# Projecting three half tiles over seven head pairs early in the last pair of a fused attention and feed-forward kernel

### What is the reference?

```python
def reference(x, Wq, Wk, Wv, Wp, weight, aux_weight1, aux_weight2, bias):   # x: 8 x 2048 x 1024, float32
    n = layernorm(x)
    q, k, v = (n @ Wq), (n @ Wk), (n @ Wv)          # 16 heads of 64
    attn = softmax(q @ k.T / 8)                     # per head
    x = x + n + concat_heads(attn @ v) @ Wp
    m = layernorm(x)
    return x + tanh(m @ weight @ aux_weight1 @ aux_weight2 + bias)
```

### What was edited?

Three halves of tiles, (4, 0), (4, 1) and (5, 0), get seven of their eight projection matmuls in the first chunks of pair 7, over pairs 0 to 6, with an addition of their own into the residual tile; their later unit keeps one matmul. The statistics of a tile's layer norm are put behind the other work of the step (`soon`) instead of into the unit. Pair 6 does its four foldings first and the projections of pair 7 after them, so its guards move later. The quarters of the first two feed-forward matrices are loaded one by one in pair 0, the first quarter of each aside, and the quarters of Wp once a chunk. Where attention ends, `finish()` runs before the late thunks.

```diff
+        early = {}
+
+        def wp_mms(t, fh, b, ks):
+            for k in ks:
                 ins = TE.matmul(bank[b], ao_k[:, k, 128 * t:128 * (t + 1)],
-                                C_k[:, k, 512 * fh:512 * (fh + 1)], start=(k == 0), stop=(k == NK - 1))
-                if k < NK - 1:
+                                C_k[:, k, 512 * fh:512 * (fh + 1)], start=(k == ks[0]), stop=(k == ks[-1]))
+                if k != ks[-1]:
                     yield 1
             mm = s_te.inc(ins)
-            need(VE, mm, x1_in[t])
+            need(VE, mm, x1_in[t], early.get((t, fh)))
             xh = x1_tile(t)[:, 512 * fh:512 * (fh + 1)]
             wp_add[(t, fh)] = bank_free[b] = s_ve.inc(VE.tensor_add(xh, xh, bank[b]))
+
+        def unit_wp_early(t, fh):
+            b = next_bank()
+            need(TE, *fold["wp_in"], aoT_in[(NP - 2, (128 * t) // QC)])
+            yield from wp_mms(t, fh, b, range(NP - 1))
+            early[(t, fh)] = wp_add[(t, fh)]
+
+        def unit_wp(t, fh):
+            b = next_bank()
+            need(TE, *fold["wp_in"], aoT_in[(NP - 1, (128 * t) // QC)])
+            yield from wp_mms(t, fh, b, range(NP - 1, NP) if (t, fh) in early else range(NP))
+            if stage["tail"]:
+                x1_stats(t, fh)
+            else:
+                soon.append(lambda: x1_stats(t, fh))
+
+        def x1_stats(t, fh):
             need(VE, wp_add[(t, fh)])
             st = st6[t % 4]
-            m = s_ve.inc(VE.bn_stats(st[:, 6 * fh:6 * (fh + 1)], xh))
+            m = s_ve.inc(VE.bn_stats(st[:, 6 * fh:6 * (fh + 1)], x1_tile(t)[:, 512 * fh:512 * (fh + 1)]))
...
-        A_in = load_big(bufA, d_A, "w1t")
-        B_in = load_big(bufB, d_B, "w2")
+        A_in, B_in = [], []
+        for i in range(4):
+            for got, dst, sems, wn in ((A_in, bufA, d_A, "w1t"), (B_in, bufB, d_B, "w2")):
+                if i == 0:
+                    got.append(load_quarter(dst, sems, wn, i, []))
+                else:
+                    quarters.append(lambda t, got=got, dst=dst, sems=sems, wn=wn, i=i: got.append(
+                        load_quarter(dst, sems, wn, i, [t])))
...
             if p + 1 == NP:
+                for t, fh in ((4, 0), (4, 1), (5, 0)):
+                    units.append(unit_wp_early(t, fh))
                 return
             mine = [folds.popleft() for _ in range(N_FOLD[p])]
-            for g in range(3 if p == 0 else 0, 4):
-                units.append(unit_k(p + 1, g))
-            for g in range(4):
-                units.append(unit_q(p + 1, g))
-            last = [lambda g=g: unit_v(p + 1, g) for g in range(3)]
-            for make in (mine + last if p == NP - 2 else last + mine):
+            keys = [lambda g=g: unit_k(p + 1, g) for g in range(3 if p == 0 else 0, 4)]
+            queries = [lambda g=g: unit_q(p + 1, g) for g in range(4)]
+            values = [lambda g=g: unit_v(p + 1, g) for g in range(3)]
+            for make in mine + keys + queries + values if p == NP - 2 else keys + queries + values + mine:
                 units.append(make())
...
-        guards = {5: guard1, 6: guard2, 7: guard3}
+        guards = {(5, 0): guard1, (6, 0): guard2, (7, 0): guard3}
+        late_guards = {(6, 2): guard1, (7, 0): guard2, (7, 2): guard3}
...
-            if quarters and step % 2 and (step == 1 or p >= NP - 2):
+            if quarters and step % 2 and (step == 1 or p == 0):
                 quarters.popleft()(pv_mm[t0 - 1])
...
-            if step == 0 and p + 1 < NP and c in guards:
-                guards[c](p + 1, PV0, False)
-            elif step in (1, 2) and prev[0] >= 0:
+            guard = (late_guards if p == NP - 2 else guards).get((c, step))
+            if step in (1, 2) and prev[0] >= 0:
                 turn_half(*prev, step - 1)
                 if step == 2 and p == NP - 1 and c:
                     push_chunk(c - 1)
-            elif step == NU // BATCH - 1:
+            if guard and p + 1 < NP:
+                guard(p + 1, PV0, False)
+            if step == NU // BATCH - 1:
                 emit_norm(p, c)
             while soon:
                 soon.pop(0)()
 
+        finish()
+        while soon:
+            soon.pop(0)()
         while late:
             late.pop(0)()
-        finish()
```

More of the change, by code:

```diff
@@ L195, in load_quarter @@
             return sems[i].inc(GP.dma_start(dst[:, 2048 * i:2048 * (i + 1)], big_d[wn][:, 2048 * i:2048 * (i + 1)]))
-        def load_big(dst, sems, wn):
-            return [load_quarter(dst, sems, wn, i, []) for i in range(4)]
         quarters = deque()
@@ L475, in emit_base @@
                                                  ALU.mult, ALU.add))
+        early = {}
+        def wp_mms(t, fh, b, ks):
+            for k in ks:
+                ins = TE.matmul(bank[b], ao_k[:, k, 128 * t:128 * (t + 1)],
+                                C_k[:, k, 512 * fh:512 * (fh + 1)], start=(k == ks[0]), stop=(k == ks[-1]))
+                if k != ks[-1]:
+                    yield 1
+            mm = s_te.inc(ins)
+            need(VE, mm, x1_in[t], early.get((t, fh)))
+            xh = x1_tile(t)[:, 512 * fh:512 * (fh + 1)]
+            wp_add[(t, fh)] = bank_free[b] = s_ve.inc(VE.tensor_add(xh, xh, bank[b]))
+        def unit_wp_early(t, fh):
[3 more added lines that the diff above has]
+            early[(t, fh)] = wp_add[(t, fh)]
         def unit_wp(t, fh):
@@ L479, in unit_wp @@
             need(TE, *fold["wp_in"], aoT_in[(NP - 1, (128 * t) // QC)])
-            for k in range(NK):
-                ins = TE.matmul(bank[b], ao_k[:, k, 128 * t:128 * (t + 1)],
-                                C_k[:, k, 512 * fh:512 * (fh + 1)], start=(k == 0), stop=(k == NK - 1))
-                if k < NK - 1:
-                    yield 1
-            mm = s_te.inc(ins)
-            need(VE, mm, x1_in[t])
-            xh = x1_tile(t)[:, 512 * fh:512 * (fh + 1)]
-            wp_add[(t, fh)] = bank_free[b] = s_ve.inc(VE.tensor_add(xh, xh, bank[b]))
+            yield from wp_mms(t, fh, b, range(NP - 1, NP) if (t, fh) in early else range(NP))
[4 more added lines that the diff above has]
+        def x1_stats(t, fh):
             need(VE, wp_add[(t, fh)])
             st = st6[t % 4]
-            m = s_ve.inc(VE.bn_stats(st[:, 6 * fh:6 * (fh + 1)], xh))
+            m = s_ve.inc(VE.bn_stats(st[:, 6 * fh:6 * (fh + 1)], x1_tile(t)[:, 512 * fh:512 * (fh + 1)]))
             if fh == 1:
```

### What does the profiler show before the change?

One profiled execution on the slowest core, in us unless ns is written; L12 is line 12 of the kernel. 1 busy time (PEld: TensorE's weight loads), 2 busy tenths in 40 slices (PEclk: granted clock), 3 DMA queues, 4 the chain that ended last, 5 costly groups with the idle time before them and its releaser, 6 DMA issues.

```text
span 696.4 us, 22467 instructions; the slowest of 8 cores (694.4 to 696.4 us)
## 1 busy us (share of the span) xinstructions
PE 669.1 (96%) x9190; PEld 434.1 (62%) x9190; DVE 285.6 (41%) x747; ACT 597.2 (86%) x604; POOL 125.5 (18%) x163
## 2 busy tenths in 40 slices
PE   4899999999999999999999999999998989999997
PEld 3556666667666866676667667766676555444443
DVE  4753333333334333433333343334332444556554
ACT  3658999999999999999999999999999989343544
POOL 7760000000000001000000000022000122466654
PEclk9999999999999999999999999999999999999999
DMA  8959700111010006410110100050024000345433
GB/s 231 292 98 166 146 2 2 17 17 18 2 17 2 3 2 108 77 18 3 23 26 2 17 2 3 2 170 15 2 37 89 2 2 28 97 153 149 122 121 121
DMA packets 13491, 41.90 MB, mean 60 GB/s; under 512 B 1616, under 2 KB 2000, under 8 KB 13392
## 3 DMA queue, kind: packets, MB, share of 16 engines
q0 software_dynamic: 5904, 15.21, 13.7%
q1 hardware_dynamic: 7200, 25.17, 11.4%
q10 hardware_dynamic: 288, 0.10, 0.1%
HBM read 46.76 MB, written 8.39 MB: 79 GB/s over the span
## 4 chain that ended last, share of the span: by engine, by line
PE 91%; DMA 2%; DVE 2%; issue 2%; ACT 2%; SPq 1%; POOL 0%; DVEq 0%; ACTq 0%; POOLq 0%
PE sc L377 19%; PE pv L403 17%; PE fl L222 15%; PE fl L260 8%; PE sc L566 5%; PE fl L348 4%; PE fl L329 4%; PE sc L481 4%; PE fl L481 3%; DMA aoT<-x 2%; PE sc L222 2%; PE fl L566 2%; ACT P L389 1%; PE pv L481 1%; PE pv L428 1%
## 5 line engine op out<-in xcount | busy, mean ns | idle before, releaser
L389 ACT ACTIVATE P<-sc,cb 128x1024 bf16<-128x1024 f32 x512 | 524.3, 1120 | 14.1 <-PE sc L377 11.2
L403 PEld LDWEIGHTS pv<-v,P 128*128 128x128 bf16 x4096 | 156.4, 97 | 53.0 <-issue 8.6
L403 PE MATMUL pv<-v,P 128*128 128x65 bf16 x4096 | 167.5, 193 | 4.8 <-DVE aoT L431 1.9
L377 PE MATMUL sc<-qT,kT 64*128 64x256 bf16 x2048 | 157.6, 272 | 2.7 <-ACT P L389 1.5
L377 PEld LDWEIGHTS sc<-qT,kT 64*128 64x128 bf16 x2048 | 78.5, 94 | 28.1 <-issue 6.0
L431 DVE CAST aoT<-pv 128x128 bf16<-128x128 f32 x126 | 36.0, 286 | 83.1 <-PE pv L428 79.7
L577 ACT ACTIVATE S<-S 128x512 f32<-128x512 f32 x30 | 18.9, 629 | 53.7 <-DVE S L573 53.7
L260 PE MATMUL fl<-wv,S 128*128 128x128 bf16 x960 | 64.0, 220 | 0.0
L260 PEld LDWEIGHTS fl<-wv,S 128*128 128x128 bf16 x960 | 54.0, 98 | 12.4 <-issue 12.1
L222 PE MATMUL fl<-S,wq 128*128 128x512 bf16 x224 | 58.0, 381 | 0.0
L222 PE MATMUL fl<-S,wk 128*128 128x512 bf16 x200 | 51.8, 381 | 0.0
(11 more groups left out here) (135 smaller groups left out, 619.2 us busy)
## 6 DMA issues: line engine op xcount, KB each, us to landing
xs<-x SPq DMA_DIRECT2D x22, 512.0 KB, 6.0
out<-S SPq DMA_DIRECT2D x15, 512.0 KB, 3.5
aoT<-x SPq DMA_DIRECT2D x8, 512.0 KB, 11.0
wk<-wqkv POOLq DMA_DIRECT2D x8, 256.0 KB, 9.0
wq<-wqkv POOLq DMA_DIRECT2D x8, 256.0 KB, 5.9
wv<-wqkv POOLq DMA_DIRECT2D x8, 256.0 KB, 5.4
bufA<-w1t POOLq DMA_DIRECT2D x4, 512.0 KB, 14.1
bufB<-w POOLq DMA_DIRECT2D x4, 512.0 KB, 24.8
```

Of the source, the lines that this page charges most:

```text
L377: ins = TE.matmul(sc[s][:, 512 * h + QC * i:512 * h + QC * (i + 1)], kT[p % 2][64 * h:64 * (h + 1), 128 * m:128 * (m + 1)], qT[p % 2][64 * ...
L389: exp_in[t] = s_se.inc(SE.activation(P[t % NPB][:], sc[s][:], AF.Exp, bias=cb[p % 2][:], scale=0.125))
L403: ins = TE.matmul(bank[PV0][:, col:col + 65], P[t % NPB][:, off:off + 128], v[p % 2][:, VW * (2 * m + h):VW * (2 * m + h) + 65], start=(u ...
```

### How long did it take before?

| | before |
|---|---|
| time, median of 3 runs | 699.46 us (698.36 to 699.96) |
| the profiled execution: its time, its span | 698.02 us, 696.4 us |
| TensorE busy | 669.1 us, 96% of the span |
| ScalarE busy | 597.2 us, 86% |
| VectorE busy | 285.6 us, 41% |
| chain that ended last, by engine | PE 91%, DMA 2%, DVE 2%, issue 2%, ACT 2% |
| exponentials (L389) | 512, 524.3 us busy |
| granted TensorE clock, 40 slices | 9 tenths or more in each |
| issue to landing, median: bufA<-w1t, bufB<-w, bufC<-wp | 14.1, 24.8, 6.2 us |

### What did the forecast say?

Exponentials were to set the pace until attention ends, with TensorE almost as full, then TensorE alone. Terms -3.9 + 1.2 + 0.6 - 0.8 + 0.4 = -2.5 us, with the loads -3.0: 696.5 us, range 694.0 to 699.0.

### What happened to the run time?

Run time stayed within half a per cent, down by 0.19%.

The changed kernel takes 697.80 us against 698.67 us for the kernel before (medians of 15 executions each): ratio 0.9981, 95% interval 0.9974 to 0.9989, so 1.3 us faster by the ratio, where 3.0 us were forecast. In some executions the cores of a die run at a lower clock and take longer (up to 801 us here); the ratios leave these out. The time lies in the range, the direction is right, and the gain is less than half of the forecast.

A forecast was written before the change was run, and what follows sets the result against it.

The forecast's parts named there:

- Fewer matmuls behind attention: Behind the end of attention: 18 matmuls fewer left on TensorE, at 0.216 us each, 3.9 us gained before the waits.
- TensorE's wait on the one PSUM bank of the filler units at the last step: Last step of attention: TensorE waits for VectorE's addition between projection and feed-forward unit, 1.2 us lost.
- the bank that is emptied behind the last values: Behind the last values: only half a unit is left to hide the emptying, another 0.6 us lost.
- The statistics of the layer norm behind the copy of the turned (transposed) chunk on VectorE: Pair 7: with the statistics behind the turn's copy, waits like one of 0.49 us go, 0.8 us gained.
- The guards: Guards that now follow a turn's copy in their step wait for it, 0.4 us lost in all.
- The spread loads: Spread-out loads: half a microsecond gained, taking the total gain from 2.5 to 3.0 us.
- The rival that the prediction named: Late guards or a late quarter stop the exponentials over 4 us, time 701 us; slower by over 0.2% given 0.07.

### Why was the prediction right in direction and too large?

The kernel became 1.3 us faster (ratio 0.9981, 0.9974 to 0.9989) because two gains of 5.0 us on a typical core, the last pair's 2.8 us and 2.2 us behind attention, were cut by two losses of 3.3 us, 2.0 us in the first of the eight head pairs (pair 0) and 1.3 us in the one before the last (pair 6). The largest gain is not the early projection that the change is named for but the order on VectorE: with the statistics put back into the projection's unit the kernel was slower than before (ratio 1.0022, 1.0009 to 1.0034). The costliest loss is the loading: with all quarters of the first two feed-forward matrices issued at once again it was faster by more than twice as much (0.9945, 0.9926 to 0.9963, against 0.9981).

The prediction added up 3.0 us of gain from four terms. One was right, two had the right sign and were too small, and one had the wrong sign. That the time fell into its range was in part luck: on a typical core the statistics gave 2.0 us more than forecast, and the guards and loads together took 3.4 us more.

- **Fewer matmuls behind attention: right.** The prediction counted 18 fewer behind the last values, 3.9 us, less 1.2 us for TensorE's wait on the one PSUM bank of the filler units at the last step and 0.6 us for the bank that is emptied behind the last values, so 2.1 us. TensorE has 390 of these matmuls left there instead of 408, and the stretch behind the last exponential became 2.2 us shorter (103.94 to 101.77 us); without the early projections it was 103.67 us. The waits are there: 0.40 and 0.94 us at the last step, and 1.35 us behind the last values where it was 0.36 us, so the second was 1.0 us and not 0.6 us.
- **The statistics of the layer norm behind the copy of the turned (transposed) chunk on VectorE: right, the size too small.** The prediction gave 0.8 us, from waits like one of 0.49 us, in which the values' matmuls stood until VectorE, busy with the statistics, had made that copy. The last pair's 64 exponentials take 68.90 us before, 66.09 us after, and 69.87 us with the statistics put back alone. The trace before has three such waits in the last pair, 1.9 us together, and one of 1.3 us for the normalising of a chunk, which also stood behind the statistics and keeps the bank of the values; the prediction left that one out. After the change there is none. What the last pair could gain was to be seen before: its 68.90 us against 66.6 us for the pairs ahead of it.
- **The guards: right, the size too small.** The guards compute a number for the next pair's exponentials; the prediction gave 0.4 us for their waiting on the copy of a turned chunk. Two guards wait 0.54 us each on TensorE, and the exponentials behind them start 1.54 and 0.91 us late; the first guard's matmuls took as long before (0.94 us), with a late start of 0.65 us. Pair 6 takes 67.97 us instead of 66.66 us, in the changed kernel and with its order and guards alone. By their length the two waits account for 1.1 of these 1.3 us; the guards and the order of the units were not tried apart.
- **The spread loads: wrong.** The prediction took half a microsecond of gain from them, and this step failed. The total of the traffic stays the same, but the last quarter lands 5 to 10 us later on a core, at 89 to 94 us instead of 82 to 85 us. Before, five of eight cores stopped once, for 0.7 to 1.5 us, in the middle of a group of score matmuls that waits for no data; after, all eight stop near 90 us, for 1.1 to 2.4 us, and seven near 83 us as well. Pair 0 takes 69.16 us instead of 67.14 us. The spread loads alone made the kernel before slower (ratio 1.0020, 1.0004 to 1.0035). Sixteen extra loads that nothing in that pair waits for, put into a quiet pair, brought stops of the same kind there, 4.2 us in that pair. So the traffic is the cause. The trace shows the way too: TensorE's instructions come in packets of 16 KB over the same DMA engines, the packet for the second stop starts 4.7 to 6.2 us behind the place of the first stop, instead of 1.8 to 2.2 us with the loads done, and the stop ends 1.4 to 1.7 us after that packet has arrived.
- **From core to core.** The prediction reckoned for one core. The stops differ from core to core, so pair 0 takes 68.5 to 72.0 us after the change, where it took 66.4 to 68.0 us. The metric is the slowest core; in the two profiled executions it gained nothing while the median core gained 1.9 us, and over the timed executions the gain was 1.3 us.

The rival that the prediction named, a late quarter or late guards that stop the exponentials for over 4 us, did not come about: the traces show no wait of a folding for a quarter, and no guard held the exponentials for more than 1.6 us.

### What carries over to other kernels?

Where an engine works through its instructions in order, put first what another engine waits for, and statistics and the like behind it: here that alone was worth about 3 us (2.9 us by the timed ratios, 3.8 us in the last pair). Here the loads were better issued early and at once; stretched over a busy stage they cost the busy engine 2.0 us though their data were early enough, because its instructions came over the same DMA engines. Cut the span by stage on every core before you put a price on a change, since a stage that takes longer than its neighbours (68.90 against 66.6 us) shows what there is to gain.

### What did the runs show of the hardware that was not expected?

TensorE stops for 0.6 to 3.2 us, put down to issue, between instructions of one group, while the core's DMA engines are at a share near 1.0. In the traces of all runs together there are 104 stops of over 0.6 us between 75 and 500 us, and each ends 0.9 to 1.7 us after a 16 KB packet of the instruction queue has arrived. Busy DMA engines alone do not bring it at once: between 56 and 80 us the kernel before has a share of 0.94 to 1.09, and seven of eight cores run on. Up to 76 us TensorE goes through 43 to 62 matmuls in 4 us, against 83 behind 84 us, so a packet of instructions lasts longer; that this is the reason was not tried. The page lists the queue of the kind "instruction" with 75 packets and 1.23 MB, 16 KB a packet. The Trainium skill, "Runtime: NRT & Kernel Launch", section "Instruction fetch mechanics", says that an engine's instructions come over a DMA queue in blocks of 16 KiB; the size of the packets agrees. It calls the cost of crossing such a boundary "mostly hidden"; here the measurement differs while loads fill the DMA engines, with up to 2.4 us a stop in the changed kernel.

A stop can cost more than its length. On core 6 of the changed kernel the granted clock of TensorE fell to 0.50 (its lower level, 1.2 GHz) after the stop near 90 us, in which it had been busy for 0.70 and 1.12 us of two stretches of 2 us; stretches of core 6 after:

```profile
90.00:92.00 2.00, 0.70 (x16) 0.34 (x12) 0.29 (x1) 1.92 (x2) 0.00 (x0) 1.00 0.92 172
92.00:94.00 2.00, 1.12 (x17) 0.94 (x18) 0.00 (x0) 0.63 (x1) 0.00 (x0) 0.96 0.14 27
94.00:96.00 2.00, 2.00 (x30) 1.72 (x27) 1.04 (x3) 0.49 (x1) 0.00 (x0) 0.50 0.04 8
```

That core's pair 0 took 72.0 us, where the median is 69.16 us, and it was the slowest. The lower clock lasted 3.4 us. It does not follow every stop: core 1, with one of 2.16 us near 90 us, kept its clock.
